# First image loaded in four quarters over two queues, and the second image's rows rebuilt in PSUM from the ends of the scan's chunks

**Trace summary.** One profiled execution on the slowest core, in us unless ns is written; L12 is line 12 of the kernel. 1 busy time (PEld: TensorE's weight loads), 2 busy tenths in 40 slices (PEclk: granted clock), 3 DMA queues, 4 the chain that ended last, 5 costly groups with the idle time before them and its releaser, 6 DMA issues.

```text
span 108.5 us, 4019 instructions; the slowest of 8 cores (107.4 to 108.5 us)
## 1 busy us (share of the span) xinstructions
PE 101.0 (93%) x1629; PEld 82.3 (76%) x1629; DVE 70.9 (65%) x183; ACT 62.1 (57%) x129; POOL 43.7 (40%) x60
## 2 busy tenths in 40 slices
PE   6999999999999979999999999899988999999950
PEld 6998776788788868777887888486967789769740
DVE  0463944736779578775846758787656686989930
ACT  5062389578663735778486668937343482971410
POOL 8932095913040638312213057630413026486600
PEclk9999999999999999999999999999999999999995
DMA  2641401523520034000341144212110000000125
GB/s 70 162 118 14 143 0 49 146 61 78 144 68 9 2 84 132 6 6 0 93 125 38 22 105 127 60 45 64 51 48 0 9 3 0 0 3 0 45 109 142
DMA packets 11042, 6.45 MB, mean 59 GB/s; under 512 B 2372, under 2 KB 10791, under 8 KB 11024
## 3 DMA queue, kind: packets, MB, share of 16 engines
q1 hardware_dynamic: 10064, 5.71, 19.3%
q10 hardware_dynamic: 960, 0.49, 1.8%
HBM read 1.36 MB, written 0.79 MB: 20 GB/s over the span
## 4 chain that ended last, share of the span: by engine, by line
PE 77%; ACT 5%; SPq 4%; DVE 4%; issue 3%; DMA 2%; POOL 1%; ACTq 0%; DVEq 0%; POOLq 0%
PE v_ps L528 8%; PE op_ps L552 7%; PE qt_ps L515 7%; PE score_ps L505 7%; PE scan_ps L656 6%; PE job_ps L598 5%; PE pt_ps L539 5%; PE op_ps L576 5%; SPq L470 4%; PE pt_ps L711 4%; PE score_ps L656 4%; DMA v_sb<-v_tok 2%; PE qt_ps L562 2%; PE scan_ps L598 2%; PE qt_ps L656 2%
## 5 line engine op out<-in xcount | busy, mean ns | idle before, releaser
L1259 POOL TENSOR_TENSOR probs<-probs,mx 128x480 f32<-128x480 f32 (+1 forms) x17 | 16.0, 944 | 46.7 <-DVE mx L1027 46.7
L1014 DVE TENSOR_TENSOR probs<-score_ps,fixed_in 128x480 f32<-128x480 f32 (+1 forms) x17 | 10.6, 622 | 7.9 <-PE score_ps L505 7.9
L845 ACT ACTIVATE v_tok<-v_ps 120x512 f32<-120x512 f32 (+1 forms) x12 | 7.2, 599 | 9.6 <-PE v_ps L528 8.7
L528 PE MATMUL v_ps<-weights,xw 99*120 99x256 f32 (+1 forms) x48 | 12.6, 385 | 0.0
L836 ACT ACTIVATE q_sb<-qt_ps 128x256 f32<-128x256 f32 x16 | 6.2, 385 | 9.9 <-PE qt_ps L515 9.7
L515 PE MATMUL qt_ps<-xp,weights 99*128 99x128 f32 x64 | 11.0, 294 | 0.0
L1027 DVE TENSOR_REDUCE mx<-probs 128x8 f32<-128x480 f32 (+1 forms) x17 | 10.6, 622 | 0.5
L831 ACT ACTIVATE probs<-probs 128x480 f32<-128x480 f32 (+1 forms) x17 | 9.8, 577 | 1.8 <-POOL probs L1259 1.8
L505 PE MATMUL score_ps<-k_bd,q_sb 64*32 64x120 f32 x512 | 10.4, 270 | 0.1
L552 PE MATMUL op_ps<-v_sb,pt_sb 128*32 128x66 f32 x480 | 10.1, 223 | 0.2 <-DVE x L1047 0.2
L552 PEld LDWEIGHTS op_ps<-v_sb,pt_sb 128*32 128x32 f32 x480 | 7.7, 108 | 3.4 <-issue 3.3
(11 more groups left out here) (151 smaller groups left out, 203.1 us busy)
## 6 DMA issues: line engine op xcount, KB each, us to landing
v_sb<-v_tok SPq DMA_DIRECT2D x24, 123.8 KB, 2.7
v_sb<-v_tok SPq DMA_DIRECT2D x8, 82.5 KB
out<-by_token SPq DMA_DIRECT2D x3, 192.0 KB, 2.0
by_token<-in_x SPq DMA_DIRECT2D x1, 384.0 KB, 3.3
v_sb<-v_tok SPq DMA_DIRECT2D x8, 41.2 KB
weights<-in_weights SPq DMA_DIRECT2D x1, 198.0 KB
by_token<-in_x ACTq DMA_DIRECT2D x1, 192.0 KB, 3.1
by_token<-in_x SPq DMA_DIRECT2D x1, 192.0 KB, 3.5
```

Source lines behind the costliest of these rows:

```text
L528: done = nc.tensor.matmul(dst, xw[:, g % 2, 2 * pair + t, 0:KC * (r1 - r0)], wv.rearrange("c (j e d) -> c e j d", e=2, d=depth), start=Tru ...
L1014: nc.vector.tensor_tensor(by_bank(probs[:, s % 2, heads_of(g), 0:NK], g), scores_of(g), by_bank(mask[:, heads_of(g)], g), ALU.add)\
L1259: nc.gpsimd.tensor_tensor(scores, scores, mx[:, s % 2, heads_of(g)].unsqueeze(2).broadcast_to(list(scores.shape)), ALU.subtract)\
```

**Starting point.**

| what | us |
|---|---|
| median of 3 runs (110.18 to 110.50) | 110.26 |
| the profiled execution's own time | 110.28 |
| its span (slowest core) | 108.5 |
| TensorE busy | 101.0 (93%) |
| VectorE busy / ScalarE busy / GpSimd busy | 70.9 / 62.1 / 43.7 |
| VectorE sum of a piece, 96x66 / 96x132 / 96x198 | 0.215 / 0.288 / 0.357 |
| ScalarE weighing of a quarter of the columns, 96x256 | 0.511 |
| GpSimd adding it to `own`, 96x256 | 0.729 |
| ScalarE weighing of rows with a strided result, 96x512 | 1.19 |
| VectorE copy of an output bank, 128x384 | 0.557 |

**Reference program.**

```python
# x: 16 x 32 x 32 x 96, float32
x = x + attention(group_norm(x))     # 3x3 windows, 8 heads of 32
x = x + scans(group_norm(x))

def s6_scan(x):                      # over a line of 32 steps
    h_t = h_{t-1} @ A + Bv * x_t     # A is 96 x 96
    y_t = Cv * h_t + (Dv + res) * x_t

# scans(x) = scan down every column + scan along every row
#          + scan on the diagonal + scan on the antidiagonal
```

**Change tried.** Image 0 comes in four quarters, alternately from the queues of ScalarE and SyncE, in place of two halves; a quarter has a semaphore of its own, and five blank products stand ahead of the first transposes in place of seven. In the scan of image 1 the nine "rest" pieces are dropped. For columns and diagonals (34 of 66 sequences) they become six products in two banks with one wide sum each. For rows nothing is summed: the inner steps as the inside pieces left them are weighed on ScalarE and turned into PSUM, and the chunk ends in front are multiplied there by A^j times diag(C). The tiles of the output hold tokens by their step in the chunk, so that a partition stores 4 tokens in one piece. VectorE now adds both halves of the diagonals, and the order of the last copies changes.

```diff
@@ paired_pieces: all nine rest pieces go, the 17 inside, pairs and end pieces stay
-    rest(1, 3, 1, "pairs0")
-    rest(1, 3, 2, "pairs0")
...
-    for power in range(1, length):
-        rest(5, 8, power, "end6")
@@ block.sync; block.scalar has the same for u in (0, 2)
-            sp.dma_start(by_token[:, 0, half], x_v[0][:, half]).then_inc(x_halves[1], 16)
+            for u in (1, 3):
+                sp.dma_start(*first_part(u)).then_inc(x_parts[u], 16)
@@ where the output goes
-    y_t = out.rearrange("b (t r) w c -> b (r w) t c", r=P // W)
+    y_t = out.rearrange("b h w c -> b (h w c)").rearrange("b (u p n) -> b u p n", u=2, p=P)
@@ TensorE
+            def weigh_powers():
+                for n, power in enumerate((T1, T2)):
+                    done = nc.tensor.matmul(job_ps[0:C, C * n:C * n + C], powers[:, power, :], c_diag[:, :], start=True, stop=True)
+                done.then_inc(weighing_done, 1)
+            def rest_products(n):
+                c0, c1 = RESTS[n]          # RESTS = [(1, 5), (5, 8)]
+                pe.wait_ge(scan_add[1], pieces_over(PIECES[1], c0 - 1, c1 - 1))
...
+                for j in range(CHUNK - 1):
+                    done = nc.tensor.matmul(rest_bank(n)[:, :, j, :], powers[:, POWER[j + 1], :], state[:, 1, c0 - 1:c1 - 1, CHUNK - 1, H:NSEQ], start=True, stop=True)
+                done.then_inc(rests_done, 1)
+            def out_inner_rows(u):
+                pe.wait_ge(rows_weighed, 1)
+                for j in range(CHUNK - 1):
+                    nc.tensor.matmul(tile(CHUNK * u + j), half_of_rows(weighed_rows[:, j], u), ident[0:C, 0:C], start=False, stop=False, is_transpose=True)
             def out_rows(u):
...
+                pe.wait_ge(ends_copied, 4)
-                for h in range(H // 2 * u, H // 2 * (u + 1)):
-                    part = slice(W * (h % CHUNK), W * (h % CHUNK) + W)
-                    nc.tensor.matmul(tile(h // CHUNK)[part], rows(1, 0, W)[:, :, h], c_diag[:, :], start=False, stop=False)
+                for j in range(CHUNK):
+                    ends, weights_ = (ends_in_front, weighed_powers[:, j, :]) if j < CHUNK - 1 else (ends_here, c_diag[:, :])
+                    for q in range(4):
+                        nc.tensor.matmul(tile(CHUNK * u + j)[32 * q:32 * q + 32], half_of_rows(ends, u)[:, 32 * q:32 * q + 32], weights_, start=False, stop=False)
@@ TensorE's order
-            keep_busy(7, pt_ps)
+            keep_busy(5, pt_ps)
...
+            for p in range(ends + 4, ends + 6):
+                scan_product(1, p)
+            rest_products(0)
+            for p in range(ends + 6, len(PIECES[1])):
+                scan_product(1, p)
+            out_inner_rows(0)
+            out_inner_rows(1)
+            rest_products(1)
             out_transposes(0)
             out_rows(0)
+            out_rows(1)
             out_transposes(1)
-            out_rows(1)
+            out_own(1)
             out_own(0)
-            out_own(1)
@@ ScalarE's order
+            weigh_powers(0, 2)
             for c0, c1 in SCAN_GROUPS:
                 scan_inputs(1, CHUNK * c0, CHUNK * c1)
+            weigh_powers(2, 3)
...
+            weigh_rows()
             own_lines()
+            copy_ends(0, 4)
+            copy_ends(4, CHUNKS)
             weigh_down(1, *DOWN_CHUNKS[1][0])
             weigh_down(1, *DOWN_CHUNKS[1][1])
-            weigh_lines(1, *LINE_CHUNKS[0])
             out_copy(0)
             tiles_copy()
@@ VectorE's order
+            for n in range(len(RESTS)):
+                rest_sum(n)
             add_down(*LINE_CHUNKS[-1])
-            add_lines(*LINE_CHUNKS[-1])
+            add_lines(*LINE_CHUNKS[1])
+            add_lines(*LINE_CHUNKS[0])
             out_copy(1)
             tiles_copy()
```

More of the change, by code:

```diff
@@ L63, in end @@
         piece(f"end{c}", back * length, slice(c, c + 1), ends, slice(c - back, c - back + 1), last, *needs)
-    def rest(c0, c1, power, *needs):
-        piece(f"rest{c0}.{power}", power, slice(c0, c1), slice(power - 1, power), slice(c0 - 1, c1 - 1), last, *needs)
     for j in range(1, length):
@@ L75, in paired_pieces, with pieces_over @@
     end(2, 1, "pairs0")
-    rest(1, 3, 1, "pairs0")
-    rest(1, 3, 2, "pairs0")
     end(5, 2, "end3", "pairs4")
     end(4, 1, "end3")
-    rest(1, 3, 3, "pairs0")
-    rest(3, 5, 1, "end2")
     end(6, 1, "end5")
     end(7, 2, "end5")
-    rest(3, 5, 2, "end2")
-    rest(3, 5, 3, "end2")
-    for power in range(1, length):
-        rest(5, 8, power, "end6")
     assert (chunks, groups) == (8, [(0, 2), (2, 5), (5, 8)])
     return pieces
-def pieces_through(pieces, chunk):
-    return max(n for n, p in enumerate(pieces) if p[1].start <= chunk < p[1].stop) + 1
+def pieces_over(pieces, c0, c1):
+    return max(n for n, p in enumerate(pieces) if p[1].start < c1 and c0 < p[1].stop) + 1
 def conv_attention_scan(nc, ins, out, shape, heads, depth, groups):
@@ L222, in conv_attention_scan @@
         state = sb("state", [C, 2, CHUNKS, CHUNK, NSEQ])
+        weighed_rows = sb("weighed_rows", [C, CHUNK - 1, H, CHUNKS])
+        ends_in_front = sb("ends_in_front", [C, H, CHUNKS])
+        ends_here = sb("ends_here", [C, H, CHUNKS])
+        weighed_powers = sb("weighed_powers", [C, CHUNK - 1, C])
         gain = sb("gain", [C, 2, 4])
@@ L234, in conv_attention_scan @@
         SCAN_BANKS = [[scan_ps], [v_ps, score_banks[0], qt_ps, score_banks[1]]]
-        OUT_BANKS = [[job_ps, pt_ps], [op_ps, scan_ps]]
+        OUT_BANKS = [[pt_ps, job_ps], [op_ps, scan_ps]]
         LAST = SLOTS - 1
@@ L312, in conv_attention_scan @@
         out_done, out_copied = sem("out_done"), [sem("out_copied0"), sem("out_copied1")]
-        tiles_done, tiles_copied = sem("tiles_done"), [sem("tiles_copied0"), sem("tiles_copied1")]
+        tiles_done, tiles_copied = [sem("tiles_done0"), sem("tiles_done1")], [sem("tiles_copied0"), sem("tiles_copied1")]
         stored = sem("stored")
         power_done, power_made = sem("power_done"), sem("power_made")
+        rests_done, rests_made = sem("rests_done"), sem("rests_made")
+        edge_zeroed, rows_weighed, ends_copied = (sem(n) for n in ("edge_zeroed", "rows_weighed", "ends_copied"))
+        weighing_done, weighing_made = sem("weighing_done"), sem("weighing_made")
         job_done, act_drained, dve_drained = sem("job_done"), sem("act_drained"), sem("dve_drained")
         parity_made = sem("parity_made")
-        x_halves, x_loaded = [sem("x_halves0"), sem("x_halves1")], sem("x_loaded")
+        x_parts, x_loaded = [sem(f"x_parts{u}") for u in range(XT_JOBS[0])], sem("x_loaded")
         norm_in, mask_in, weights_in, drift_in, scan_in = (sem(n) for n in ("norm_in", "mask_in", "weights_in", "drift_in", "scan_in"))
@@ L368, in columns @@
         def columns(i, t0, t1):
-            return state[:, i].rearrange("c a j n -> c (a j) n")[:, t0:t1, 0:W]
+            return state[:, i].rearrange("c a j n -> c (a j) n")[:, t0:t1, H:H + W]
         def rows(i, t0, t1):
-            return state[:, i].rearrange("c a j n -> c (a j) n")[:, t0:t1, W:W + H]
+            return state[:, i].rearrange("c a j n -> c (a j) n")[:, t0:t1, 0:H]
         def diagonal(i, k):
@@ L388, in conv_attention_scan @@
         PIECES = [scan_pieces(CHUNKS, CHUNK, [(0, 4), (4, 8)]), paired_pieces(CHUNKS, CHUNK, SCAN_GROUPS)]
+        RESTS = [(1, 5), (5, 8)]
+        REST_BANKS = [pt_ps, job_ps]
         SCAN_FROM = SLOTS - 4
@@ L393, in conv_attention_scan, with rest_bank, half_of_rows @@
         NORM2_SLOT = STRIPS + 2
+        def rest_bank(n):
+            c0, c1 = RESTS[n]
+            return REST_BANKS[n][0:C, 0:(c1 - c0) * (CHUNK - 1) * (W + 2)].rearrange("c (a j n) -> c a j n", j=CHUNK - 1, n=W + 2)
+        def half_of_rows(ap, u):
+            return ap[:, HALF * u:HALF * u + HALF, :].rearrange("c h a -> c (h a)")
         def pieces_at(s, k):
@@ L406, in conv_attention_scan, with first_part @@
         POWER_SLOT = 3
+        def first_part(u):
+            n = NJ // XT_JOBS[0] * C
+            return by_token[:, 0, n * u:n * u + n], x_v[0][:, n * u:n * u + n]
         block = ctx.enter_context(nc.Block())
@@ L415, in tiles_to_store @@
             n = TILES // 2
-            return y_t[1][:, n * u:n * u + n, :], by_token[:, 1, n * C * u:n * C * (u + 1)].rearrange("p (t c) -> p t c", c=C)
+            return y_t[1, u], by_token[:, 1, n * C * u:n * C * (u + 1)]
         def chunk_rows(c0, c1):
@@ L443, in _ @@
         def _(sp):
-            half = slice(NJ // 2 * C, NJ * C)
             sp.dma_start(ident, ins["constants"][:, 0:P]).then_inc(norm_in, 16)
-            sp.dma_start(by_token[:, 0, half], x_v[0][:, half]).then_inc(x_halves[1], 16)
+            for u in (1, 3):
+                sp.dma_start(*first_part(u)).then_inc(x_parts[u], 16)
             for r in range(2):
@@ L660, in out_transposes @@
                 pe.wait_ge(y_ready, u + 1)
+                pe.wait_ge(rests_made, u + 1)
                 for j in range(NJ // 2):
@@ L665, in tile @@
             def tile(t):
```

(89 more changed lines are left out.)

**Effect.** Slower: a run takes 2.7% more time than it did.

| | before | after |
|---|---|---|
| median, us (four runs each) | 110.28 | 113.26 |
| lowest run, us | 110.18 | 113.02 |
| span of the profiled execution, us | 108.5 | 111.6 |
| TensorE busy, us | 101.0 | 102.8 |

The ratio is 1.0267, 95% interval 1.0247 to 1.0287. By the medians the kernel is 3.0 us slower, where 1.9 us less was forecast. One of the four runs after took 117.0 us, with one core at a mean granted clock of 0.955; it counts in the median and not in the ratio.

The account below looks back on a forecast made before the run. The prediction took the chain through front and tail to set the end, with the attention between only shifting. It summed 110.26 - 0.5 (front) - 0.6 (tail) - 0.8 (stores) = 108.4 us, range 107.4 to 109.5.

Parts of the forecast that it names:

- a gain of 0.5 us in the front: Start of the kernel, image 0's loading: last statistics end at 6.0 us instead of 6.58, a gain through the whole chain.
- the way to the other side: Front and last stores: TensorE at half rate a while longer, stores 1 us later; 110.9 us, slower given 0.06.
- late stores: End of the kernel, within the slower case: ScalarE's extra work delays the last stores by 1 us.
- The scan's new end: Tail, image 1's scan: last copy ends near 104.4 us instead of 105.03, a gain of 0.6 us.
- the wide sums: Tail, VectorE: two wide sums, 0.6 and 0.5 us, replace nine sums totalling some 2.8 us with gaps.
- the last sum: Tail, VectorE: the wide sums end at 100.9 us, where the last sum ended at 101.43 before.
- The column add: Tail, after the last sum: it ends at 101.75 us, against 102.31 before.
- GpSimd's two sums of weighed columns: Tail, after ScalarE weighs the columns: GpSimd needs 2 x 0.73 us, with VectorE's second line add and copies behind it.
- The stores: 0.8 us forecast: End of the kernel: the store on ScalarE's queue takes 2.2 us to land instead of 3.0, a gain of 0.8 us.
- whole pieces and two stores further apart: Last stores: whole 1536-byte pieces per partition and wider spacing of two stores, given for landing in 2.2 us.

**Why the prediction was wrong.**

The forecast was 108.4 us (107.4 to 109.5), 1.9 us faster than before; measured were 113.26 us, 3.0 us slower.

**Main cause.** The two blank products (products of zeros that only keep TensorE busy) that were taken away at the start were not free time; they kept TensorE busy until image 0 began to land. Without them it stands idle while the loads arrive, on the slowest core 0.88 us for the last quarter, and then runs at 1.2 GHz in place of 2.4 until about 14 us: six blank products after the statistics took 2.93 us in place of 1.60, the first keys started at 11.0 us in place of 9.5 and the first scores at 14.1 in place of 11.4. With blank products put into the gaps between the quarters, the six took 1.60 us again on all eight cores. With the line gains moved, so that the second loss below is out, the kernel took 109.49 us with the old halves and seven blanks, 112.10 with the old halves and five, and 112.18 with quarters and five. Five blanks alone account for 2.6 us.

**The step that failed: a gain of 0.5 us in the front.** It took the blank products for the bound, because they run straight into the transposes, and subtracted two of them, 0.96 us. But the blanks ended just when the data came: the first half landed 3.1 us after its issue at 0.76, near 3.9, and the transposes started at 4.2, so there was little to gain. This was read on one core; on core 3 of the same run TensorE already waited 0.66 us for the second half. The quarters were taken to arrive about as fast as the halves, the second of which landed near 4.7 us. The last quarter was issued as the third transfer of its queue and became usable at 5.7 us on the slowest core, 6.3 on another. And the step gave the idle time no cost of its own. The last statistics ended at 6.85 in place of the forecast 6.0, against 6.58 before.

**The case that the prediction priced too low.** It named this mechanism as the way to the other side (gaps between quarters, products at the lower rate for longer), put it at 110.9 us together with 1 us from late stores, and gave slower a chance of 0.06. The late stores did not come. What it missed in size is that the lower rate then holds for the first keys and queries as well, on the critical chain, and that eight cores draw and the slowest counts. The slowest core was 2.7 us late at the first scores and 3.4 us late at the last statistics of image 1; where the other 0.7 us arose was not traced. In a run of quarters with five blanks four cores of eight kept the clock and four lost it, 88.2 to 88.8 us against 89.6 to 91.7 at those statistics.

**A loss that the prediction did not have.** In image 1's scan a small VectorE operation on one element per partition, the line gain, took 1.1 us in place of 0.15 on all cores, because GpSimd's sum of 1.27 us started 0.18 us ahead of it. Issued one scan sum earlier it took 0.14 to 0.16, and the kernel went from 113.26 to 112.18 us. By the Trainium skill ("SBUF — State Buffer", "SBUF: two separate sides") a VectorE operation with two inputs in SBUF and a GpSimd operation that reads SBUF lock each other out for a whole instruction. The trace agrees: it ended 0.02 us after GpSimd's, while sums that take one input from PSUM kept their 0.28 and 0.36 us beside it.

**The scan's new end: 0.6 us forecast for the last copy, none came.** With the old front and the early line gains the last copy ends 16.29 us after the last statistics, 16.24 before. The terms: the wide sums were mis-sized little (0.57 and 0.47 us, forecast 0.6 and 0.5), but the second waits 0.32 us for its products, so the last sum ends only 0.22 us earlier in place of 0.5. The column add takes 1.12 us in place of 0.85, as GpSimd's two sums of weighed columns now run beside it (1.87 us for both, forecast 2 x 0.73); in a core where they overlapped by only 0.3 us it took 0.85 and they took 1.41. The first of VectorE's four line adds behind it takes 0.60 us, the others 0.23. Timeline of the same core, 102.9 to 103.0 us:

```profile
102.94 0.60 DVE L1204 SCALAR_TENSOR_TENSOR own<-state,vecs,own 96x16 f32<-96x16 f32 x1
```

It ends at 103.54, 0.05 us behind GpSimd's second sum. TensorE's last two groups of transposes wait for the line adds, and the last copy waits for the second of those groups. So the forecast had the right engine in front of the last copy, GpSimd, and its terms too small; that put the chain back to where it was.

**The stores: 0.8 us forecast.** This held: with the old front, from the last copy to the end of the span it is 2.4 us in place of 3.3 in the mean of the eight cores, 0.85 us (1.1 on the slowest). It is what the whole kernel gains at the end: 109.49 us against 110.25, ratio 0.9936 (0.9912 to 0.9961). Of the two reasons that the forecast gave, whole pieces and two stores further apart, neither was tested alone.

**What to carry to other kernels.**

Work that only keeps TensorE busy ahead of a load has to last until the load lands on the slowest core; before cutting it, take the landing times of all cores and not those of one. Where the time is that of the slowest of eight cores, a loss that strikes a core only now and then is paid almost in full, and one core's trace does not show it. When a small VectorE operation with both inputs in SBUF stands near a long GpSimd one, look at which of them comes first: here a turn of their order by 0.3 us cost 1.1.

**What the runs showed of the hardware.**

An idle stretch of 0.5 to 1.3 us during the first microseconds can cost 1.0 to 3.4 us by the last statistics of image 1, against the cores of the same run that run their six blanks at 133 ns. The same idle stretch does not always do so: with quarters, five blanks and the early line gain, a core that waited 0.93 us for a load worked at 2.4 GHz from then on, and one that waited 0.61 us ran at the lower clock until about 13 us. Why one escapes was not settled.

The loss can also come late. In the kernel with filled gaps, core 5 had TensorE idle 0.79 us for the blocked line gain, and its granted clock fell to a half about 2.5 us later, at 99.2 us, under continuous work. Windows: stretch, busy time of PE, PEld, DVE, ACT and POOL (instructions), granted clock, DMA share, GB/s:

```profile
97.00:99.00 2.00, 2.00 (x11) 1.24 (x11) 1.60 (x6) 1.78 (x2) 1.37 (x3) 1.00 0.00 0
99.00:101.00 2.00, 2.00 (x11) 1.68 (x11) 1.11 (x5) 1.64 (x5) 1.19 (x1) 0.56 0.00 0
101.00:103.00 2.00, 2.00 (x13) 2.00 (x12) 0.44 (x2) 0.09 (x2) 0.00 (x0) 0.50 0.00 0
```

That core's span was 113.1 us, while six of the others had 108.6 to 109.4. A core at a mean granted clock of 0.953 to 0.955, as this one, stands in 5 of the 12 runs of the three kernels in which the line gain is blocked (113.6 to 117.0 us), and in none of the 22 runs of the four kernels in which it comes earlier. The counts speak for the blocked operation as what brings these falls; only this one fall has a trace, so that is likely and not shown.

A 192 KB store landed in 1.9 us on ScalarE's queue when each partition's 1536 bytes lay together, and in 3.0 before, when they lay in pieces of 384 bytes. The two last stores also stood further apart (issued 0.5 us apart in place of 0.3); the shares of the two were not separated.
